# Masked attention with paired score blocks: one shift and one sum per pair, row sums on GpSimd, a bank of their own for some products

### Which function is being tuned?

```python
L, B, S, D, H, HID = (6, 4, 1024, 128, 16, 512)
smask = (i[:, None] & i[None, :]) == 0            # queries i, keys i: 3**10 allowed pairs per head
def layer(h, p):
    q, k, v = ...                                 # [B, H, S, 8]
    scores = jnp.einsum('bhqd,bhkd->bhqk', q, k) * scale
    scores = scores * smask                       # masked scores are 0, not -inf
    a = jax.nn.softmax(scores, axis=-1)
    att = jnp.einsum('bhqk,bhkd->bhqd', a, v)
    h = _ln(h + att @ wo + bo_, g1, be1)
    h = _ln(h + jax.nn.gelu(h @ w1 + b1_, approximate=False) @ w2 + b2_, g2, be2)
```

### Which lines change?

Block j (below 64) and block j+64 now lie side by side. In block j the queries with bit 6 clear and set are two rows of columns; block j+64 is a third such row. A copy of the shift's lower half is put behind the shift in the second PSUM buffer, and a third row is put behind `q_t` for the sums (`den3`), so that one operation shifts, and one sums, all three rows. All sums are GpSimd's. The running maximum goes block by block as before, but into `red` alone; both halves are masked after the last unit. The products of the blocks j below 64 with bit 5 set go to a bank of their own (the lower half of `red`), whose rows hold only the queries with bit 5 clear, so that no split by bit 6 is needed; one addition joins them. The step `up00` of the tail moves from behind the last unit to behind unit 15, the feed-forward's banks change, and the key projection of the next iteration waits for the last shift.

```diff
+    half = BLOCKS // 2
+    left = sorted(range(1, half), key=lambda j: (-block_cols(j), -(j >> (BITS - 2)), j))
+    out, col = [(0, 0, block_cols(0)), (half, block_cols(0), block_cols(half))], 3 * HALF
+    while left:
+        for j in left:
+            n, room = block_cols(j), HALF - col % HALF
+            if n <= room and (n + n // 2 <= room or n == room):
+                out += [(j, col, n), (j + half, col + n, n // 2)]
+                col += n + n // 2
+                left.remove(j)
+                break
+        else:
+            col += room
     return out, col
...
+        PAIRS = [(START_OF[j], n // 2, off, k, rs) for j, _, n in PLACE if 0 < j < BLOCKS // 2 for off, k, rs in trios(j)]
+        PE_SLOT = {4: ["project0"], 6: ["mean0"], 8: ["var0"], 15: ["up00"]}
...
             def den_by_token(i):
-                pe.wait_ge(s_den, i * len(LOWP) + len(LOWP))
-                pe.wait_ge(s_dend, i * (len(HIGHP) + 1) + len(HIGHP) + 1)
+                pe.wait_ge(s_den, i * NDEN + NDEN)
...
                     for j, col, nj in ORDER[u]:
+                        apart = side_bank(j)
+                        if apart is not None:
+                            for off, n, rs in pieces(apart, nj, nbits=BITS - 1):
+                                for p in DIAGONAL:
+                                    last = mm(view_queries(side_sums[p, :], rs), vd[p, :, j],
+                                              view_block(score[p, col + off:col + off + n], rs),
+                                              start=(j == SIDE[0]), stop=(j == SIDE[-1]), skip_group_check=True)
+                            continue
                         for top in (0, 1):
...
                     s = view_block(score[:, col + off:col + off + n], rs)
-                    high = k - (NMAX - UPPER)
-                    side = "q_t" if high > 0 and high % 2 else "red"
-                    r = view_queries(q_t[:] if side == "q_t" else red[:], rs)
+                    r = view_queries(red[:], rs)
                     if k == 0:
...
-                        dve.wait_ge(s_max, base + newest[side])
+                        dve.wait_ge(s_max, base + k)
                         V.tensor_tensor(r, r, s, ALU.max).then_inc(s_max, 1)
...
-                for k, (u, col, off, n, rs) in enumerate(MAXP):
-                    s = view_block(score[:, col + off:col + off + n], rs)
-                    last = V.tensor_tensor(s, view_queries(ring[:, 0, :], rs), s, ALU.add)
+                        col, row, off, n, rs = PAIRS[k - 2]
+                        s = view_trio(score[:, col:col + 3 * row], row, off, n, rs)
+                        last = V.tensor_tensor(s, view_rows(shift3, rs), s, ALU.add)
...
-                for k, (u, col, off, n, rs) in enumerate(HIGHP):
-                        V.tensor_tensor(r, r, s, ALU.add).then_inc(s_dend, 1)
...
+                lacking = n_t[:].rearrange("p (a two r) -> p a two r", two=2, r=32 * LO)[:, :, 0, :]
+                V.tensor_tensor(lacking, side_sums.rearrange("p (a r) -> p a r", r=32 * LO), lacking, ALU.add)\
+                    .then_inc(s_add, 1)
...
+                for k, (a, z) in enumerate(PAIR_UNITS):
+                        pool.wait_ge(s_den, base + k)
+                        col, row, off, n, rs = PAIRS[k - 2]
+                        r = view_rows(den3[:], rs)
+                        P.tensor_tensor(r, r, view_trio(score[:, col:col + 3 * row], row, off, n, rs), ALU.add)\
+                            .then_inc(s_den, 1)
+                pool.wait_ge(s_den, base + NDEN - 1)
+                P.tensor_tensor(q_t[:, 0:HALF], q_t[:, 0:HALF], den3[:, SEQ:SEQ + HALF], ALU.add).then_inc(s_den, 1)
```

More of the change, by code:

```diff
@@ L42, in block_cols @@
     return LO << (BITS - bin(j).count("1"))
[L45 to L70, removed]
-def placement():
[L76 to L81, removed]
+def placement():
+    half = BLOCKS // 2
[11 more added lines that the diff above has]
+            col += room
     return out, col
@@ L87, with pieces @@
 SUNITS = (SCORE_COLS + UNIT - 1) // UNIT
-GAP = (sum(n for j, _, n in PLACE if j < BLOCKS // 2),
-       [c for j, c, _ in PLACE if j == BLOCKS // 2][0])
-def pieces(j, n, fixed_top=None, max_runs=2):
+def pieces(j, n, fixed_top=None, max_runs=2, nbits=BITS):
     held = {}
     if fixed_top is not None:
-        if j >> (BITS - 1) & 1:
+        if j >> (nbits - 1) & 1:
             if fixed_top:
                 return
-        held[BITS - 1] = fixed_top
+        held[nbits - 1] = fixed_top
     def runs(held):
         out = []
-        for k in range(BITS - 1, -1, -1):
+        for k in range(nbits - 1, -1, -1):
             kind = "fix" if (j >> k & 1 or k in held) else "free"
@@ L136, in split @@
             return
-        top = max(k for k in range(BITS) if not j >> k & 1 and k not in held)
+        top = max(k for k in range(nbits) if not j >> k & 1 and k not in held)
         yield from split({**held, top: 0})
@@ L141, in pieces, with trios, runs, split @@
     yield from split(held)
+def trios(j):
+    def runs(held):
+        out = []
+        for k in range(BITS - 2, -1, -1):
+            kind = "fix" if (j >> k & 1 or k in held) else "free"
+            val = held.get(k, 0)
+            if out and out[-1][0] == kind and kind == "free":
+                out[-1][1] += 1
+            elif out and out[-1][0] == kind:
+                out[-1] = [kind, out[-1][1] + 1, out[-1][2] * 2 + val]
+            else:
+                out.append([kind, 1, val])
+        return out
+    def split(held):
+        rs = runs(held)
+        strides = sum(r[0] == "free" for r in rs) - (rs[-1][0] == "free") + (rs[0][0] != "free")
+        if strides <= 2:
+            off = sum(LO << sum(1 for q in range(k) if not j >> q & 1) for k, v in held.items() if v)
+            yield off, LO << sum(r[1] for r in rs if r[0] == "free"), rs
+            return
+        top = max(k for k in range(BITS - 1) if not j >> k & 1 and k not in held)
+        yield from split({**held, top: 0})
+        yield from split({**held, top: 1})
+    yield from split({})
+def view_rows(ap, rs):
+    if rs[0][0] == "free":
+        wide = [["free", 0, 0]] + rs[1:]
+        names = [f"r{q}" for q in range(len(rs))]
+        sizes = {f"r{q}": (3 << r[1] if q == 0 else 1 << r[1]) for q, r in enumerate(rs)}
+        index = [slice(None) if r[0] == "free" else r[2] for r in wide]
+    else:
+        names = ["c"] + [f"r{q}" for q in range(len(rs))]
+        sizes = {"c": 3, **{f"r{q}": 1 << r[1] for q, r in enumerate(rs)}}
+        index = [slice(None)] + [slice(None) if r[0] == "free" else r[2] for r in rs]
+    v = ap.rearrange("p (" + " ".join(names) + " l) -> p " + " ".join(names) + " l", l=LO, **sizes)
+    return v[tuple([slice(None)] + index + [slice(None)])]
+def view_trio(ap, row, off, n, rs):
+    free = [(f"r{q}", 1 << r[1]) for q, r in enumerate(rs) if r[0] == "free"]
+    if rs[0][0] == "free":
+        free[0] = (free[0][0], 3 * free[0][1])
+        names = " ".join(k for k, _ in free)
+        return ap.rearrange(f"p ({names} l) -> p {names} l", l=LO, **dict(free))
+    part = ap.rearrange("p (c n) -> p c n", c=3)[:, :, off:off + n]
+    names = " ".join(k for k, _ in free)
+    return part.rearrange(f"p c ({names} l) -> p c {names} l", l=LO, **dict(free))
 def view_queries(ap, rs):
@@ L173, with side_bank @@
 ORDER = [product_order(u) for u in range(SUNITS)]
-LAST_LOW = [j for blocks in ORDER for j, _, _ in blocks if j < BLOCKS // 2][-1]
-LAST_HIGH = ORDER[-1][-1][0]
-FIRST_HIGH = [j for blocks in ORDER for j, _, _ in blocks if j >= BLOCKS // 2][0]
+PV_ORDER = [j for blocks in ORDER for j, _, _ in blocks]
+def side_bank(j):
+    if j < BLOCKS // 2 and j >> 5 & 1:
+        return j & 31
+    return None
+SIDE = [j for j in PV_ORDER if side_bank(j) is not None]
+MAIN = [j for j in PV_ORDER if side_bank(j) is None]
+MAIN_LOW = [j for j in MAIN if j < BLOCKS // 2]
+assert SIDE[0] == 32 and MAIN[0] == 0
 def adaln_kernel(nc, x_t, pe_t, wa, wb, lnf, c_t, wmod, w_gate, we1, we3, we2,
@@ L198, in adaln_kernel @@
         keys, vt, ct, qry = (big[:, (8 + i) * SEQ:(9 + i) * SEQ] for i in range(4))
-        score = sb("score", [128, SCORE_COLS])
+        shift3 = ring.rearrange("p a n -> p (a n)")[:, 0:3 * HALF]
+        score = sb("score", [128, SUNITS * UNIT])
         h_in = sb("h_in", [128, SEQ])
-        q_t = sb("q_t", [128, SEQ])
+        den3 = sb("den3", [128, 3 * HALF])
+        q_t = den3[:, 0:SEQ]
         n_t = sb("n_t", [128, SEQ])
@@ L387, in adaln_kernel @@
         NMAX = len(MAXP)
[L388 to L401, removed]
+        MAX_STEPS = NMAX + 2
+        START_OF = {j: col for j, col, _ in PLACE}
+        PAIRS = [(START_OF[j], n // 2, off, k, rs) for j, _, n in PLACE if 0 < j < BLOCKS // 2 for off, k, rs in trios(j)]
+        FIRST_UNITS = [(0, 0), (1, 1)]
+        PAIR_UNITS = FIRST_UNITS + [(c // UNIT, max(col for j, col, _ in PLACE if col < c + 3 * r) // UNIT)
```

(97 more changed lines are left out.)

81 lines of the change are left out of this document (27 added, 54 removed).

### What does the profiler show before the change?

How to read it: one execution, slowest core, us unless ns; L and a number is a source line. 1 busy time by engine, 2 the same in 40 slices (tenths; PEclk the granted TensorE clock), 3 DMA queues, 4 the chain that set the end, 5 groups by cost and what they waited for, 6 DMA issues and landing times.

```text
span 3269.8 us, 155211 instructions
## 1 busy us (share of the span) xinstructions
PE 2899.8 (89%) x67324; PEld 1905.3 (58%) x67324; DVE 2453.0 (75%) x8607; ACT 1884.5 (58%) x2133; POOL 1464.7 (45%) x2621
## 2 busy tenths in 40 slices
PE   5789998989999998899999899899899989864998
PEld 3656666666665665666666566566666656622333
DVE  3878788778788787878878878787787887826444
ACT  5455665666675665566566566556666656543222
POOL 2545544643753654464374365446437436500000
PEclk8899999999999999999999999999999999976999
DMA  3001001101100100110110110011011011020000
GB/s 111 4 24 45 30 18 45 45 3 45 45 20 28 45 30 18 45 35 14 45 45 10 38 45 24 25 45 36 12 45 45 10 38 36 24 82 0 7 10 10
DMA packets 54544, 105.00 MB, mean 32 GB/s; under 512 B 6768, under 2 KB 34800, under 8 KB 53920
## 3 DMA queue, kind: packets, MB, share of 16 engines
q1 hardware_dynamic: 50464, 82.98, 7.4%
q10 hardware_dynamic: 3456, 12.58, 1.4%
HBM read 66.18 MB, written 29.36 MB: 29 GB/s over the span
## 4 chain that ended last, share of the span: by engine, by line
PE 55%; DVE 26%; ACT 10%; issue 8%; POOL 1%; DMA 1%; SPq 0%; DVEq 0%; POOLq 0%; ACTq 0%
PE acc L662 19%; PE ring L621 12%; DVE red L1042 10%; PE ring L573 5%; DVE red L1110 4%; ACT score L864 4%; PE red L567 3%; DVE score L1082 2%; PE ring L584 2%; PE acc L749 2%; PE ring L738 2%; PE ring L739 2%; PE acc L601 1%; ACT L767 1%; PE ring L513 1%
## 5 line engine op out<-in xcount | busy, mean ns | idle before, releaser
L1289 POOL TENSOR_TENSOR q_t<-q_t,score 128x32 f32<-128x32 f32 (+5 forms) x2304 | 998.8, 434 | 180.5
L621 PE MATMUL ring<-big 32*32 32x64 f32 (+5 forms) x26688 | 870.2, 283 | 105.8 <-ACT score L864 65.9
L662 PEld LDWEIGHTS acc<-score,big 32*32 32x32 f32 x37440 | 774.8, 135 | 303.1 <-issue 247.5
L662 PE MATMUL acc<-score,big 32*32 32x128 f32 (+6 forms) x37440 | 904.3, 248 | 43.0 <-issue 40.9
L1042 DVE TENSOR_TENSOR red<-red,score 128x32 f32<-128x32 f32 (+5 forms) x2520 | 759.5, 301 | 156.0 <-ACT score L864 84.6
L621 PEld LDWEIGHTS ring<-big 32*32 32x32 f32 x26688 | 631.0, 135 | 364.8 <-issue 313.0
L864 ACT ACTIVATE score<-ring 128x1024 f32<-128x1024 f32 (+3 forms) x456 | 420.0, 938 | 494.6 <-PE ring L621 494.3
L1082 DVE TENSOR_TENSOR score<-ring,score 128x64 f32<-128x64 f32 (+6 forms) x3312 | 662.5, 274 | 0.8
L884 ACT ACTIVATE score<-score 128x1024 f32<-128x1024 f32 (+3 forms) x456 | 430.3, 969 | 274.5 <-DVE score L1082 264.4
L1274 POOL TENSOR_TENSOR n_t<-big,n_t 128x1024 f32<-128x1024 f32 x24 | 56.9, 2371 | 943.1 <-ACT n_t L879 943.1
L1264 POOL TENSOR_TENSOR big<-big 128x512 f32<-128x512 f32 x240 | 301.8, 1258 | 267.5 <-DMA v_scratch<-big 250.6
(11 more groups left out here) (194 smaller groups left out, 2853.3 us busy)
## 6 DMA issues: line engine op xcount, KB each, us to landing
wb_s<-in_wb SPq DMA_DIRECT2D x24, 581.0 KB, 4.8
h_in<-h_scratch SPq DMA_DIRECT2D x24, 512.0 KB, 3.6
v_scratch<-big SPq DMA_DIRECT2D x24, 512.0 KB, 2.7
big<-v_scratch SPq DMA_DIRECT2D x384, 32.0 KB
res<-h_scratch SPq DMA_DIRECT2D x24, 512.0 KB, 3.6
h_scratch<-att ACTq DMA_DIRECT2D x24, 512.0 KB, 3.3
wa_s<-in_wa SPq DMA_DIRECT2D x24, 193.5 KB, 2.4
score<-in_x_t SPq DMA_DIRECT2D x8, 512.0 KB, 6.2
```

The source lines that it names most:

```text
L621: last = mm(view_block(dst[p, c:c + n], rs), kd[p, :, j], view_queries(qry[p, :], rs), start=True, stop=True)
L662: last = mm(view_queries(acc[p, :], rs), vd[p, :, j], view_block(score[p, col + off:col + off + n], rs), start=(j == 0), stop=(j == LAST_H ...
L1289: P.tensor_tensor(r, r, s, ALU.add).then_inc(s_den, 1)
```

### How long did it take before?

| | before |
|---|---|
| median of the runs | 3263.4 us |
| the profiled execution | 3271.56 us, span 3269.8 us |
| busy over the span | PE 2899.8 us (89%), DVE 2453.0 (75%), ACT 1884.5 (58%), POOL 1464.7 (45%) |
| score stage, 1580 to 1628 us: busy | PE 42.11 us, DVE 40.83, ACT 24.03, POOL 15.06 |
| transition, 1628 to 1640 us | PE 10.92 us, DVE 10.46, ACT 7.73, POOL 1.69 |
| exponential stage, 1640 to 1680 us | PE 38.71 us, DVE 28.11, ACT 29.11, POOL 34.91 |
| its end, 1680 to 1698.8 us | PE 18.47 us, DVE 15.79, ACT 13.11, POOL 9.27 |
| granted TensorE clock in these four stretches | 0.96, 0.86, 1.00, 1.00 |

### Did it help?

The edit cost 13.3% of the run time.

The changed kernel takes 3699.7 us (median of 4 runs, 3697.36 to 3703.17) against 3262.6 us: a ratio of 1.133, interval 1.130 to 1.136. It is 437 us slower, 18 us an iteration; forecast were 108 us.

A forecast was written before the change was run, and what follows sets the result against it. The prediction took VectorE's maxima (score stage) and TensorE (exponential stage) to bound an iteration of 118.3 us. Late sums +2, one chain +6.5, transition -2.3, less slack, gave +4.5 us, times 24 +108 us: 3370 us, between 3290 and 3450.

The forecast's parts named there:

- Dropping VectorE's sums and merging the shifts frees an engine that has time: VectorE: its 13.2 us of sums hide behind TensorE's products; dropping them and merging 27.6 us of shifts mostly frees idle capacity.
- The side bank drops about 250 product instructions and saves 2 to 3.5 us an iteration, but cannot be cashed: TensorE's products, 37.7 us an iteration: about 250 of 1560 instructions go, saving 2 to 3.5 us, lost if sums are late.
- GpSimd's work grows by 6 to 8 us and its sums end last: GpSimd, exponential stage: sums ready at about 1698 to 1700, so the products' saving is lost and 1 to 3 us added.
- One chain of maxima costs 6 to 7 us an iteration: VectorE, score stage: the 65 or so maxima of blocks from 64 on grow from about 11 to about 18 us.
- The transition gets shorter by 2 to 2.5 us, since up00 leaves it: Transition between stages: moving up00 takes out 3.3 us of TensorE's work, masking gives some back: -2 to -2.5 us.
- +2 us for the exponential stage: Exponential stage: GpSimd's late sums lose the products' saving and add 1 to 3 us, entered as +2 us an iteration.
- The sum, +2 +6.5 -2.3 = about +5 us: Whole iteration: late sums +2, single chain of maxima +6.5, shorter transition -2.3; less some slack +4.5 us, times 24: +108 us.
- The range, 3290 to 3450 us: Whole kernel: 3370 us predicted, between 3290 and 3450; slower by over 0.5% with chance 0.80, within 0.5% 0.06, faster 0.14.

### Why was the prediction right in its direction and far off in its size?

**The main cause of the measured outcome.** The change made the kernel 437 us slower (3262.6 to 3699.7 us) through two things that lie on the path in every iteration, with a third close behind them.

- *All running maxima in one chain on VectorE.* Each waits for the one before, 0.25 us from start to start, where two alternating tiles allowed 0.14 us. This part alone, put into the kernel before, took it from 3265.3 to 3459.6 us: 194 us.
- *Blocks placed by size.* The diff sorts the blocks so that all small ones come last. TensorE's instructions become short there, and it runs out of them: 166 gaps of over 0.8 us (260 us together) against 26 (34 us) before, 151 of them ended 1.1 to 1.7 us after an instruction transfer had ended. They lie in both stages, 4.0 us of an iteration while scores are made and 7.0 us while the products run. With the sizes mixed and nothing else changed the gaps fell to 15 (16 us), and the time from 3699.7 to 3542.9 us: 157 us.
- *All row sums on GpSimd.* As the change was, they ended 7 us before their use and cost nothing. They are the next limit: with the sizes mixed TensorE waits 3.8 us an iteration for them, so the 157 us are less than the gaps cost. With two chains and mixed sizes the kernel took 3494.2 us with GpSimd on 29% of the path, and with 12 of the 74 accumulations left out 3337.9 us. The Trainium skill, GPSIMD Engine Reference, section "Elementwise — side-by-side cycle accounting", has an elementwise addition on GpSimd take about twice as long as on VectorE. The trace agrees: an addition of 512 columns took 1.27 us on GpSimd and 0.68 us on VectorE.

The three overlap, so the numbers do not add up to the 437 us. Even the last kernel stays 77 us above the kernel before on its chip (3260.4 us): its score stage takes 56.8 us instead of 52.8 us. What these 4 us are was not tried. The trace names a candidate in the move of `up00` (the first feed-forward product of the iteration before): its GELU now runs on ScalarE ahead of the last copy of scores, which so comes 3.1 us behind the copy ahead of it instead of 1.0 us, and TensorE waits 3.6 us an iteration for that copy. The wait for VectorE ahead of the attention's projection, 2.7 us instead of 0.6 us, is another.

**Point by point.**

- *"Dropping VectorE's sums and merging the shifts frees an engine that has time": right.* VectorE's busy time fell by 253 us and the kernel got slower.
- *The side bank drops about 250 product instructions and saves 2 to 3.5 us an iteration, but cannot be cashed: the saving right, its loss wrong.* It drops 248; without it the changed kernel took 3761.6 us instead of 3699.7 us, 2.6 us an iteration.
- *GpSimd's work grows by 6 to 8 us and its sums end last: the size right, the place wrong.* From the product with the masked weights to the last sum it took 53.4 us before (1638.31 to 1691.70) and 61.6 us after (1868.45 to 1930.06), 8.2 us more. But the sums did not end last: they were ready 7 us before their use, because TensorE had become slower still. I had taken the products' duration as given apart from the saving.
- *One chain of maxima costs 6 to 7 us an iteration: right mechanism, somewhat small.* Alone it cost 8.1 us (194 / 24), 6.1 us of it in the score stage. Most of the rest is the clock: TensorE waits for the last maxima (5.7 us in one iteration) and then runs `down0`, the feed-forward product ahead of the attention products, in 4.95 instead of 3.60 us on the mean. The sum had no term for what a wait does to the clock of the work behind it.
- *The transition gets shorter by 2 to 2.5 us, since up00 leaves it: wrong.* The 3.3 us that `up00` was given came from a row at half clock; in 22 of the 24 iterations before it took 1.9 us. The time from the last score product to `down0` went from 7.7 to 14.6 us, at a granted clock of 0.63 instead of 0.99 (to the end of `down0`). Most of that is the one chain, which alone, in the kernel before, makes it 14.5 us; but with two chains in the changed kernel it was still 10.6 us: moving `up00` put its GELU ahead of the last copy of scores on ScalarE, and TensorE waits for that copy.
- *What was missing altogether, and the step that failed: the order of the blocks.* The diff replaced a packing that mixed sizes within each bank by a sort by size, and the prediction passed over it since columns and pieces stay the same. In the last 37 us of the exponential stage TensorE issued 967 instructions and idled 8 us, in the 27 us ahead of it 391 and no idle time. I had priced the products at their average over the stage, 24 ns an instruction, though the change redistributed them within it, and so forecast +2 us for the exponential stage, by late sums alone; it grew by 8.5 us. With the sizes mixed again and nothing else changed the kernel took 157 us less.
- *The sum, +2 +6.5 -2.3 = about +5 us, taken as 4.5 us and 108 us in all: added up wrong.* The terms make 6.2 us, 149 us in all. The measured change is 18.2 us an iteration, 437 us.
- *The range, 3290 to 3450 us,* had the one chain and late sums in it, and nothing for the order or the clock.

### What carries over to other kernels?

When a change reorders work, look at how many instructions fall into each stretch of it, not only at totals: an engine that keeps up on average can run out of instructions, or meet its slowest dependent chain, where all small pieces stand together. A chain of read-modify-write operations on one tile has a beat of its own, and a second accumulator halved it here. When several limits lie close together, a repair shows only the part down to the next one, so repair them in pairs before calling one of them small; and count a wait ahead of TensorE twice, once as the wait and once as the half clock behind it.

### What did the runs show of the hardware?

- VectorE's maxima of 64 columns started 0.27 us apart (median) where each waits for the one just before, and 0.13 us apart where two tiles alternate. The Trainium skill, VectorE: DVE Perf Modes, section "The DRAIN you can't avoid", reports for eight copies that a semaphore after each cost nothing over one after the last. For these small operations a wait on the one just before did cost time, and the measurement decides.
- After the change TensorE stood still for up to 3.7 us without waiting for any semaphore, and in 151 of 166 such gaps it went on 1.1 to 1.7 us after an instruction transfer of 16 KB had landed. There was one such transfer for every 255 of its instructions, before and after, and two never started less than 3.24 us apart; that this spacing is the limit of the supply is inferred from the traces, not tried by itself. The longest of the three gaps shown began while the stores and loads of the iteration were under way (36% DMA share from 1911 to 1921 us); whether they delayed that transfer was not tried.
- The granted clock fell to its half level (1.2 of 2.4 GHz) in stretches of 251 us in all before and 773 us after, mostly after TensorE had waited or had run with gaps. The key projection took 1.95 us at full clock, the value projection 3.78 us in the same iteration at the half level.
